# The last stage of a four-part token mixer: trees laid out with nodes on partitions, path counts by a constant matrix, and the next group's RWKV between the trees

### What is the reference?

```python
# RWKV (L1_attn): last_x is x shifted by one step
k, v, r = xk @ Wk.T, xv @ Wv.T, xr @ Wr.T      # x mixed with last_x, one mix for each
wkv = wkv_log_space(exp(time_decay), time_first, k, v)   # a scan over the 512 steps
x = x + (wkv * sigmoid(r)) @ Wo.T
# modulation (L1_cond2)
ys = cond * 256 ** -0.5
y2 = ((x * ys) @ weight) * rsqrt((ys * ys) @ (weight * weight) + 1e-8)
# trees (L1_ffn), PAR = 8, DEPTH = 7, N_NODES = 255
logits = y2 @ W_in.T + b_in                    # 8 * 255 = 2040 columns
decisions = logits > 0
acts = silu(logits)
current = 0; dmap = one_hot(current)
for d in range(DEPTH):
    moves = decisions[..., current]
    current = (current - (2 ** d - 1)) * 2 + moves + (2 ** (d + 1) - 1)
    dmap = dmap + one_hot(current)
out = x + (acts * dmap) @ W_out.T
```

### What was edited?

The trees are laid out with nodes on partitions and 512 tokens along the free dimension, in two halves of 127 inner nodes and 128 leaves for each tree. ScalarE applies silu with the bias as it reads PSUM, VectorE makes the decisions as 0 and 1 in bf16, and one constant bf16 matrix (ancestors with +1 or -1, made on GpSimd) multiplies the decisions on TensorE; a node lies on the path where the product reaches a constant threshold. The hidden values go to the down projection without a transpose. The loops over groups are unrolled, and the RWKV of the next group is cut into pieces, one after each tree, in the streams of TensorE, VectorE and ScalarE; k and v are copied out of PSUM by ScalarE. GpSimd makes the products of the shifted tokens and the two products with the carried sums. W_out and the biases are loaded in the new layout.

```diff
+        v = carve([("winF", KD * WID), ("woutF", 2 * PAR * D), ("bF", 2 * PAR), ("wk", KD * D), ("wv", KD * D), ("wrr", KD * D),
                    ("wor", KD * D), ("wc", KD * D), ("vec", 5 * KD), ("om", 3 * KD), ("negw", KD), ("ys", KD * B),
                    ("ys2", KD * B), ("wc2", KD * D), ("dmod", KD * B), ("dm1", KD * B),
...
+                   ("pS", KD * (B + TT)), ("bS", KD * (B + TT)), ("sS", KD * (B + TT)), ("anc", 2 * P), ("anp", 2 * P),
+                   ("anb", P), ("one1", 1), ("thr", 2)]
+                  + [(n, KD * TT) for n in ("x3a", "x3b", "y2a", "y2b", "fin", "kS", "vS", "kp", "pd", "ev", "mm", "k1", "q",
+                                            "er", "tS", "tB", "num")])
...
+        hid = [w[:].rearrange("p a k n -> p (a k n)").bitcast(F32)[:, c * 2 * TT:(c + 1) * 2 * TT].rearrange(
+            "p (h t) -> p h t", h=2) for w, c in ((wA3, 0), (wA3, 1), (wB3, 0))]
+        dec = [hW[:].rearrange("p a k t -> p (a k t)").bitcast(BF16)[:, c * TT:(c + 1) * TT] for c in range(2)]
...
+        def half(t, h):
+            return slice(t * NODES + h * INNER, t * NODES + h * INNER + HALF[h])
...
+            tree = d["fWoutT"].rearrange("(t n) m -> n t m", n=NODES)
+            for h in range(2):
+                sp.dma_start(woutF[0:HALF[h], h::2], tree[h * INNER:h * INNER + HALF[h]]).then_inc(d_p2, 16)
+                sp.dma_start(bF[0:HALF[h], h * PAR:(h + 1) * PAR], d["fb"][h * INNER:h * INNER + HALF[h]]).then_inc(d_p2, 16)
+            for j in range(NT):
                 for k in range(KD):
-                    sp.dma_start(out[k * P:(k + 1) * P, bass.ds((j - 1) * TT, TT)], fin[:, k]).then_inc(d_out, 16)
-            sp.wait_ge(d_out, 16 * KD * (NT + 1))
+                    sp.wait_ge(f_fin, KD * j + k + 1)
+                    sp.dma_start(out[k * P:(k + 1) * P, j * TT:(j + 1) * TT], fin[:, k]).then_inc(d_out, 16)
+            sp.wait_ge(d_out, 16 * KD * NT)
         @block.gpsimd
         def _(pool):
-            prime(pool, [(d_out, 16 * KD)])
...
+            pool.wait_ge(M_x2, NSLOT)
+            pool.wait_ge(B_ring, T + 1)
+            pool.wait_ge(r_om, 1)
+            pool.sem_inc(go, 1)
+            def olds(r, a):
+                wait(pool, r_kvr, 3 * KD * (r - 1) + KD * (a + 1))
+                for k in range(KD):
+                    nc.gpsimd.tensor_scalar(xf[KD * a + k], hBall[:, k, r * TT:(r + 1) * TT], om[:, a, k:k + 1], None,
+                                            ALU.mult).then_inc(r_tmp, 1)
+            def carried(r):
+                wait(pool, r_e1, (KD + 1) * (r + 1))
+                wait(pool, r_s, 2 * KD * B * (r + 1))
+                wait(pool, r_num, 6 * r)
+                pool.sem_inc(go, 1)
+                nc.gpsimd.tensor_tensor(tS, q, sS[:, :, 0:TT], ALU.mult).then_inc(r_qs, 1)
+                nc.gpsimd.tensor_tensor(tB, q, bS[:, :, 0:TT], ALU.mult).then_inc(r_qs, 1)
+            for a in range(3):
+                olds(0, a)
+            nc.gpsimd.memset(one1, 1.0).then_inc(f_anc, 1)
+            nc.gpsimd.memset(anc, 0.0).then_inc(f_anc, 1)
+            done = 2
+            for l in range(1, DEPTH + 1):
+                n, at = 2 ** (l - 1), 2 ** l - (l < DEPTH)
+                up = slice(n - 1, 2 * n - 1)
+                pool.wait_ge(f_anc, done)
+                kids = anc[:, at:at + 2 * n].rearrange("p (i z) -> p i z", z=2)
+                nc.gpsimd.tensor_tensor(kids[:, :, 0], anc[:, up], ident[:, up], ALU.subtract).then_inc(f_anc, 1)
+                nc.gpsimd.tensor_tensor(kids[:, :, 1], anc[:, up], ident[:, up], ALU.add).then_inc(f_anc, 1)
+                done += 2
+            pool.wait_ge(f_anc, done)
+            pool.sem_inc(go, 1)
+            nc.gpsimd.tensor_copy(anb, anc).then_inc(f_anc, 1)
+            nc.gpsimd.tensor_scalar(anp, anc, 0.0, None, ALU.max).then_inc(f_anc, 1)
+            for r in range(NT):
+                carried(r)
+                if r + 1 < NT:
+                    for a in range(3):
+                        olds(r + 1, a)
...
+            pe.wait_ge(A_sm, 2 * T)
+            pe.wait_ge(B_sm, 3 * T)
+            pe.wait_ge(B_xe, 2 * NSLOT)
+            pe.wait_ge(A_xe, 2 * (NSLOT + 1))
+            pe.wait_ge(r_m2, 1)
+            def square(dst, w, src, done):
                 for m in range(KD):
                     for k in range(KD):
...
+                        last = mm_(dst[m], w[:, k, m * P:(m + 1) * P], src[k], start=k == 0, stop=k == KD - 1)
+                    last.then_inc(done, 1)
+            four = [ps[:, 4], ps[:, 5]]
+            def project(r, a):
+                pe.wait_ge(r_xf, 3 * KD * r + KD * (a + 1))
+                if a == 0:
+                    wait(pe, f_y2, KD * r)
+                else:
+                    wait(pe, r_kv, 2 * KD * r + KD * a)
+                square(four, (wk, wv, wrr)[a], xf[KD * a:KD * (a + 1)], r_kvr)
+            def mixed(r):
+                pe.wait_ge(r_rw, r + 1)
+                pe.wait_ge(r_er, KD * (r + 1))
+                square(four, wor, [num[:, k] for k in range(KD)], r_o)
+            def modulated(r):
+                pe.wait_ge(f_xs, r + 1)
+                square(four, wc, [xs[:, k] for k in range(KD)], f_c2)
+            def logits(j, t):
+                g = PAR * j + t
+                if t == 0:
+                    pe.wait_ge(f_y2, KD * (j + 1))
+                for h in (1, 0):
+                    wait(pe, f_S, 2 * (g - 1) + 2 - h)
+                    if h == 0:
+                        wait(pe, f_D, g)
                     for k in range(KD):
...
+                        last = mm_(ps[0:HALF[h], h], winF[:, k, half(t, h)], y2[j % 2][:, k], start=k == 0, stop=k == KD - 1)
+                    last.then_inc(f_L, 1)
+            def paths(g):
+                pe.wait_ge(f_D, g + 1)
+                for h in (1, 0):
+                    wait(pe, f_M, 2 * (g - 1) + 2 - h)
+                    mm_(ps[0:HALF[h], 2 + h], anb[0:INNER, h * P:h * P + HALF[h]], dec[g % 2][0:INNER], start=True,
+                        stop=True).then_inc(f_C, 1)
+            def down_(j, t):
+                g = PAR * j + t
+                if t == 0:
+                    wait(pe, f_fin, KD * j)
+                pe.wait_ge(f_M, 2 * g + 2)
+                for h in range(2):
                     for m in range(KD):
...
+                        last = mm_(ps[:, 6 + m], woutF[0:HALF[h], 2 * t + h, m * P:(m + 1) * P], hid[g % 3][0:HALF[h], h],
+                                   start=t == 0 and h == 0, stop=t == PAR - 1 and h == 1)
+                last.then_inc(f_dn, 1)
+            pe.wait_ge(f_anc, 2 * DEPTH + 4)
+            for h in range(2):
+                last = mm_(ps[0:HALF[h], 0, h:h + 1], anp[0:INNER, h * P:h * P + HALF[h]], one1[0:INNER], start=True, stop=True)
+            last.then_inc(f_thr, 1)
+            for a in range(3):
+                project(0, a)
+            mixed(0)
+            modulated(0)
+            pe.wait_ge(f_thr, 3)
+            for j in range(NT):
+                for u in range(PAR + 2):
+                    if u < PAR:
+                        logits(j, u)
+                    if 1 <= u <= PAR:
+                        paths(PAR * j + u - 1)
+                    if j + 1 < NT and u < 3:
+                        project(j + 1, u)
+                    if u >= 2:
+                        down_(j, u - 2)
+                    if j + 1 < NT and u == PAR:
+                        mixed(j + 1)
+                    if j + 1 < NT and u == PAR + 1:
+                        modulated(j + 1)
...
+            def take(r, a):
+                for m in range(KD):
+                    act.wait_ge(r_kvr, 3 * KD * r + KD * a + m + 1)
+                    if a == 0:
+                        wait(act, r_q, 2 * r)
+                        nc.scalar.copy(kS[:, m], ps[:, 4 + m]).then_inc(r_kv, 1)
+                    elif a == 1:
+                        wait(act, r_num, 6 * r)
+                        nc.scalar.copy(vS[:, m], ps[:, 4 + m]).then_inc(r_kv, 1)
+                    else:
+                        wait(act, r_num, 6 * r)
+                        fn(er[:, m], ps[:, 4 + m], ACT.Exp, scale=-1.0).then_inc(r_er, 1)
+            def decays(r):
+                act.wait_ge(r_kp, r + 1)
                 fn(kp, kp, ACT.Exp).then_inc(r_e, 1)
...
+                act.wait_ge(r_pd, r + 1)
                 for k in range(KD):
                     fn(pd[:, k], pd[:, k], ACT.Exp, bias=negw[:, k:k + 1]).then_inc(r_d, 1)
...
+            def shares(r):
+                act.wait_ge(r_q, 2 * r + 1)
                 for k in range(KD):
                     fn(k1[:, k], k1[:, k], ACT.Exp, bias=vec[:, 1, k:k + 1]).then_inc(r_e1, 1)
+                act.wait_ge(r_q, 2 * r + 2)
                 fn(q, q, ACT.Exp).then_inc(r_e1, 1)
...
+            def silus(j, t):
+                g = PAR * j + t
+                wait(act, f_dn, g - 2)
+                for h in (1, 0):
+                    act.wait_ge(f_L, 2 * g + 2 - h)
+                    if h == 0:
```

(270 more changed lines are left out.)

55 lines of the change are left out of this document (3 added, 52 removed).

### Where does the old version spend its time?

One profiled execution on the slowest core, in us unless ns is written; L12 is line 12 of the kernel. 1 busy time (PEld: TensorE's weight loads), 2 busy tenths in 40 slices (PEclk: granted clock), 3 DMA queues, 4 the chain that ended last, 5 costly groups with the idle time before them and its releaser, 6 DMA issues.

```text
span 3348.7 us, 130371 instructions
## 1 busy us (share of the span) xinstructions
PE 2908.6 (87%) x49200; PEld 2610.3 (78%) x49200; DVE 2037.2 (61%) x10414; ACT 1130.9 (34%) x5347; POOL 305.9 (9%) x1164
## 2 busy tenths in 40 slices
PE   6777669999999999999999999999999974857757
PEld 4444469999999998999999999999999962525435
DVE  5555546574756647475674846557484656776756
ACT  2222124352534425253342524335252422212111
POOL 2000001110111111011110101111010100000000
PEclk9787767859587685967768586776958675978879
DMA  2000330000000000000000000000000020000000
GB/s 90 0 0 0 99 110 4 3 6 3 5 4 3 5 2 6 3 4 4 3 5 2 5 3 4 4 3 5 3 5 3 4 80 1 1 6 6 0 6 6
DMA packets 26085, 42.24 MB, mean 13 GB/s; under 512 B 7887, under 2 KB 18375, under 8 KB 25159
## 3 DMA queue, kind: packets, MB, share of 16 engines
q1 hardware_dynamic: 25415, 33.46, 3.0%
HBM read 31.36 MB, written 2.10 MB: 10 GB/s over the span
## 4 chain that ended last, share of the span: by engine, by line
PE 80%; DVE 12%; issue 4%; ACT 2%; DVEq 0%; DMA 0%; POOL 0%; SPq 0%; ACTq 0%; POOLq 0%
PE ps L613 32%; PE ps L672 20%; PE ps L684 9%; PE ps L784 3%; PE ps L583 3%; PE ps L760 2%; PE ps L546 1%; PE ps L477 1%; PE ps L566 1%; PE ps L777 1%; DVE arena L1436 1%; PE ps L742 1%; PE ps L645 1%; DVE arena L1420 1%; PE ps L748 1%
## 5 line engine op out<-in xcount | busy, mean ns | idle before, releaser
L613 PE MATMUL ps<-hfA,wA 128*128 128x4 bf16 (+2 forms) x18432 | 589.0, 170 | 73.6 <-DVE hfA L1121 38.2
L613 PE MATMUL ps<-hfB,wB 128*128 128x4 bf16 (+2 forms) x18432 | 596.4, 170 | 56.4 <-DVE hfB L1182 33.3
L613 PEld LDWEIGHTS ps<-hfA,wA 128*128 128x128 bf16 x18432 | 539.8, 104 | 107.8 <-DVE hfA L1121 33.3
L613 PEld LDWEIGHTS ps<-hfB,wB 128*128 128x128 bf16 x18432 | 548.1, 104 | 79.8 <-DVE hfB L1182 27.5
L1242 DVE TENSOR_TENSOR sgM<-sgM,ps 128x256 f32<-128x256 f32 x352 | 148.4, 422 | 594.5 <-ACT sgM L873 594.5
L672 PE MATMUL ps<-hA,arena 128*128 128x128 f32 x3392 | 472.2, 290 | 0.0
L672 PEld LDWEIGHTS ps<-hA,arena 128*128 128x128 f32 x3392 | 442.2, 206 | 0.0
L873 ACT ACTIVATE sgM<-ps 128x256 f32<-128x256 f32 x352 | 135.3, 384 | 797.9 <-PE ps L672 797.9
L684 PE MATMUL ps<-hE,arena 128*128 128x128 f32 x2816 | 372.1, 275 | 0.0
L684 PEld LDWEIGHTS ps<-hE,arena 128*128 128x128 f32 x2816 | 342.7, 192 | 0.0
L1080 DVE TENSOR_REDUCE smB<-ps 128x8 f32<-128x32 f32 x1536 | 289.5, 188 | 51.7 <-PE ps L613 32.8
(11 more groups left out here) (250 smaller groups left out, 3845.6 us busy)
## 6 DMA issues: line engine op xcount, KB each, us to landing
arena<-in_rg SPq DMA_DIRECT2D x7, 640.0 KB, 7.6
arena<-in_ru SPq DMA_DIRECT2D x7, 640.0 KB, 8.0
arena<-in_rd SPq DMA_DIRECT2D x7, 640.0 KB, 8.4
arena<-in_xT SPq DMA_DIRECT2D x2, 1024.0 KB, 6.5
outT<-arena SPq DMA_DIRECT2D x8, 256.0 KB, 2.7
arena<-in_fWinT SPq DMA_DIRECT2D x1, 2040.0 KB, 9.4
arena<-in_fWoutT SPq DMA_DIRECT2D x1, 1920.0 KB, 13.1
arena<-in_WinT SPq DMA_DIRECT2D x1, 1160.0 KB, 9.4
```

The source lines that it names most:

```text
L613: last = mm_(y[:, m - lo, q, 0:parts], w3[:, part, k, cols[m] * P:(cols[m] + 1) * P], h3[:, 0:parts, k], start=part == 2 and m == lo and k ...
```

### How long did it take before?

| what | value |
|---|---|
| time, median of 3 runs | 3356.12 us (3352.33 to 3356.49) |
| profiled execution | 3350.41 us |
| its span | 3348.7 us |
| TensorE (PE) busy | 2908.6 us (87%) |
| VectorE (DVE) busy | 2037.2 us (61%) |
| ScalarE (ACT) busy | 1130.9 us (34%) |
| GpSimd (POOL) busy | 305.9 us (9%) |
| mean granted TensorE clock | 0.756 of full speed |

### What did the forecast say?

The prediction took TensorE to bound the groups of the last stage. It summed 2849 + 15 + 3 x 80 + 68 = 3172 us, and with the median 7 us above the span forecast 3179 us, between 3150 and 3215.

### Did it help?

The kernel now needs 5.8% less time.

The kernel takes 3159.26 us (median of 4 runs, 3156.63 to 3161.51) where the one before took 3354.22 us in the same session (4 runs): a ratio of 0.9419, 95% interval 0.9403 to 0.9435. It is 195 us faster; 3179 us were forecast, with a range of 3150 to 3215. The profiled execution took 3158.66 us with a span of 3156.7 us.

A forecast was written before the change was run, and what follows sets the result against it.

The forecast's parts named there:

- TensorE becomes the limit of a group: In the last stage's 512-token groups, TensorE's work sets the time: 74 us fp32 plus at most 7 us path matmuls.
- The forecast of 55 us of VectorE's work in a group: VectorE stays below TensorE in a group: 28.35 us RWKV, 19 us tree passes, some 8 us mixes and rest.
- the 8 us put down for mixes and the rest: Last term of VectorE's 55 us in a group: some 8 us beside RWKV and the tree passes.
- A group takes 80 us: Each group of 512 tokens in the last stage takes 80 us, with waits where groups join; before, the period was 136.5 us.
- The 74 and 7 us: TensorE's work for a group: 84 fp32 calls at 0.88 us, so 74 us; 16 path matmuls, at most 7 us.
- The strongest case against the forecast: TensorE's clock stays at 0.50 in the groups: 150 us or more each, about 3440 us in all; slower had chance 0.02.
- The first group starts some 15 us later: First group's exposed RWKV, to about 2849 us, grows some 15 us: TensorE waits for six products and small GpSimd operations.
- The last group takes 68 us: Last group, with no RWKV beside it: 64 calls, 56 us; with paths, tail and store 68 us.
- Median less span, 7 us: Whole kernel: the median time lies 7 us above the profiled span, added at the end of the sum.

### Why was the prediction right, and where its terms were off?

The time fell by 195 us, from 3354 to 3159 us, and 3179 us had been forecast. The main cause is that TensorE, which had worked 94.1 of 136.5 us of a group, now works 76.5 of 78.3 us, at a granted clock of 1.00. Of the 192 us between the two spans, the first three groups gave 176 and the last one 26, and a later start took 10 back. Two halves of the change bring this about. With the new trees, but the RWKV of the next 512 tokens put behind them again, the kernel took 3262 us: the trees and the rest of the change are worth 91 us, the spreading 103 us.

- **TensorE becomes the limit of a group.** Right, and shown from both sides. With half of the logits' matmuls left out (13.7 us a group) the kernel took 3118.0 us, 41 us less. With the reciprocal left out of three groups (6.7 us of VectorE's work each) it took 3156.1 us, 3 us less, which is within the spread of the runs. The forecast of 55 us of VectorE's work in a group met 54.9 us, in part by luck: its RWKV part, 28.35 us, was read from a window of 40.5 us that begins some 10 us after RWKV does (the whole stretch had 35.2 us in 51.2), and the 8 us put down for mixes and the rest, with tree passes at 0.8 us that took 0.70 to 0.75, made that up.
- **A group takes 80 us.** It takes 78.3 us. The fp32 part was priced right: 84 calls at 0.88 us, from calls of 510 columns in the kernel before, and eight records (four calls) now follow each other after 3.44 us, 0.86 us a call. The bf16 path matmuls were bounded by half of an fp32 call, 0.44 us each, 7 us a group. Two of them take 0.43 us from start to start, so 3.4 us a group. The 74 and 7 us make 81 before any wait, so the 80 was a round choice below its own terms; the group has 1.7 us of waits.
- By the Trainium skill, "FP8 and Floating Point Precision", section "TensorE Precision Notes", true fp32 takes four passes through the array; the trace agrees, as a bf16 call of 512 columns takes 0.215 us here and an fp32 call 0.86 us.
- **The clock.** The strongest case against the forecast was a clock that stays at 0.50, as in the recurrence earlier in the kernel. It did not come: from 2860 us on, every group shows 1.00. With the RWKV put behind the trees the stretch without tree work had 0.71 again, with TensorE 22.8 of 53.3 us busy, so a filled TensorE also gave back the clock.
- **The first group starts some 15 us later.** The step that was most mis-sized for its length: it starts 10 us later, and only 7.4 us of that arise in this stage. GpSimd's six products (9.7 us) and path matrix (5.3 us) do take 15 us ahead of the first projection. But the forecast added them in full and took nothing off for the copy and the mixes that VectorE had made in that place, 4.6 us from 2788.82 us to the projection at 2793.40 us, nor for GpSimd's earlier start: 1.7 us after the recurrence's last copy, where VectorE's copy had come 5.6 us after it. The other 2.6 us lie ahead of the stage: the recurrence's last copy came at 2783.2 us before and at 2785.9 us now, and between 2785.5 and 2790.1 us in the profiles of the four experiments. Why is not known, and the forecast's term came nearer by it. Behind the first projection the RWKV of the first group took as long as before (55.3 against 55.2 us).
- **What held the first projection.** Its inputs were ready 11 us before it began: VectorE's first two mixes ended at 2792.3 us. TensorE stood at the matmul that makes the thresholds from the path matrix, which comes ahead of the projections in its queue and waited until 2802.6 us. Putting it behind them, or making the matrix in an earlier, idle time of GpSimd, was not tried.
- **The last group takes 68 us.** It takes 63.4 us: 58.9 us of TensorE's work and 4.5 us of tail. Of the 5 us too many, 3.6 are the path matmuls again.
- **Median less span, 7 us.** The distance is 2.6 us (3159.26 less 3156.7). The 7 us came from the profile before, whose execution (3350.41 us) happened to lie 6 us below the median of 3356.12; between one execution and its own span lie 1.7 us there and 2.0 us now. Of the 20 us between forecast and time, 5 lie in the start, 5 in the three groups, 5 in the last group and 4 here.
- **What the forecast did not size: the two halves.** It summed the new groups without asking what the trees alone bring. Eight trees took 85.3 us before and 58.9 us now, with TensorE's idle time in them gone (13.6 us before) and its busy time down from 71.7 to 58.9 us. The transposes (10.9 us busy) went, against 4.8 us of path matmuls; the logits went from 29.9 to 28.9 us and the down projection from 31.6 to 28.6 us (busy times of lines, which overlap a little, so that they add up to more than the whole). How far the clock took these two down, 0.92 before and 1.00 now, and how far the 128-column form of the down projection before, was not separated.
- **Why the pieces.** With VectorE's RWKV beneath the trees but in one piece the kernel took 3230.8 us: TensorE waited 7.1 and 13.8 us a group, and after the first wait its granted clock was 0.57 for 6 us. The second wait is for a tree's decisions, which VectorE made behind the piece; the first is for a silu that stood in ScalarE's queue behind an exponential that needed the piece. So the gain of the spreading needs pieces short enough for the next tree's decisions to come in time, and an order on ScalarE that fits them; how the two share the 72 us was not separated.

### What carries over to other kernels?

Where two stages take turns and one leaves TensorE idle, price the overlapped group by TensorE's calls at the rate of a dense stretch of the same trace, check that every other engine's sum stays below it, and add what stays exposed at both ends. Cut the other stage into pieces shorter than the look-ahead of the engine that is to be kept busy; the same work in one piece, with ScalarE's order left as it was, gave back 72 of 103 us here. When work moves to another engine, subtract what it replaces on the path, not only add what it costs.

### What did the runs show of the hardware?

- VectorE slowed down beside GpSimd. An addition of two 1024-column sources from SBUF, 1.22 us in the kernel before with GpSimd idle (its line 1431), took 3.00 us in the first group while GpSimd made a product of two such sources and then began the products for the next mixes (timeline of the kernel after, GpSimd and VectorE):

```profile
2830.14 2.00 POOL L464 TENSOR_TENSOR arena<-arena 128x1024 f32<-128x1024 f32 x1
2830.22 3.00 DVE L1522 TENSOR_TENSOR arena<-arena 128x1024 f32<-128x1024 f32 x1 [1.89 <-POOL arena L463]
2832.11 6.75 POOL L454 TENSOR_SCALAR wAx<-hBall,arena 128x512 f32<-128x512 f32 x3
2833.14 1.22 DVE L1524 TENSOR_TENSOR arena<-arena 128x1024 f32<-128x1024 f32 x1
...
2835.94 6.57 DVE L1531 RECIPROCAL arena<-arena 128x512 f32<-128x512 f32 x2
2838.85 4.63 POOL L454 TENSOR_SCALAR wBx<-hBall,arena 128x512 f32<-128x512 f32 x3
```

- By the Trainium skill, "GPSIMD Engine Reference", section "1. Specifications", GpSimd shares its SBUF interface with VectorE and contends with VectorE instructions that have two SBUF inputs. The first VectorE row agrees. The second, two inputs as well, kept its usual 1.22 us beside GpSimd's one-input products (line 454), and there it was GpSimd that took longer: 6.75 us for three products, where the next three, beside VectorE's one-input reciprocal, took 4.63 us. What decides which of the two is slowed was not tested. In a group with trees it costs little, since VectorE has slack there (line 1522 took 1.81 us in the second group).
- TensorE stayed at clock 1.00 from 2860 us to the end at 3157 us, 97% busy and nearly all of it fp32, with no drop.
